# Mixer prologue: step factors of two chunks made in one pass, those of the other five one operation a slot

### What does this kernel compute?

```python
p = params.reshape(Bsz, T, N_HEADS, PARAM_DIM)
A = jax.nn.softplus(p[..., 0])
dt = jax.nn.sigmoid(p[..., 1])
S = 1.0 / (1.0 + dt * dt * A)
def step(carry, inp):
    ...
    z = s * (z - d * a * xs + d * bu)
    xs = xs + d * z
    y = jnp.einsum('bhn,bhnp->bhp', Ct, xs)
```

### What does the change do?

- The factors of chunks 0 and 1 (columns 0 to 239, `early`) are made before the local recurrence, by the same eight operations as before; those of chunks 2 to 6 (columns 240 to 839, `late`) are made one operation at the end of each of the first eight slots without tiles.
- ACT makes its exponentials and logarithms in two pieces, early and late.
- The temporary lies in `sg` and no longer in `xh`, and the two memsets of `xh` and `xinit` stand ahead of the wait for the parameters.
- POOL zeroes the second half of `kern` after `local_start(0)`, no longer before; a wait for it stands in ACT's `boundary`.

```diff
--- before.py
+++ after.py
@@ -549,7 +549,6 @@
         rows = sb("rows", [SEQ, STEPS, 2 + L])
         part_rows = sb("part_rows", [SEQ, 8, 2 + L - STEPS])
         unit_rows = sb("unit_rows", [SEQ, 2, L])
-        tmp_all = xh[:, :, :, :, :].rearrange("s o r k w -> s (o r k w)")[:, 0:TP]
         kern = sb("kern", [L, 2, SEQ, L])
         coef = sb("coef", [L, 2, 4, SEQ])
         phi_rhs = sb("phi_rhs", [SEQ, 2, 2, B])
@@ -564,6 +563,8 @@
         u = sb("u", [L, 2, DI])
         ud = sb("ud", [L, 2, DI])
         sg = sb("sg", [L, 4, DI])
+        tmp_all = sg[0:SEQ, :, :].rearrange("t k n -> t (k n)")[:, 0:TP]
+        early, late = slice(0, 2 * L), slice(2 * L, TP)
         sq = sb("sq", [L, 2, EP])
         rs = sb("rs", [L, 2, 2 * H])
         rn = sb("rn", [L, 2, 2 * H])
@@ -643,8 +644,7 @@
                 eng.memset(halo[:, :, :, :], 0.0).then_inc(s_mem, 1)
                 eng.memset(kern[:, 0, :, :], 0.0).then_inc(s_mem, 1)
                 eng.memset(state[:, :, :], 0.0).then_inc(s_mem, 1)
-                eng.memset(kern[:, 1, :, :], 0.0).then_inc(s_mem, 1)
-                eng.wait_ge(s_mem, 5)
+                eng.wait_ge(s_mem, 4)
                 eng.wait_ge(s_const, 16 * 12)
 
                 def local_start(lc):
@@ -752,22 +752,24 @@
                                       u[:, p, :].rearrange("t (h q) -> t h q", h=H),
                                       dskip[:, :].unsqueeze(2).to_broadcast([L, H, P]), ALU.mult).then_inc(e["ud"], 1)
 
-                eng.wait_ge(s_prep, 14)
+                eng.wait_ge(s_prep, 15)
                 settle(eng, sp.settled)
                 local_start(0)
+                eng.memset(kern[:, 1, :, :], 0.0).then_inc(s_mem, 1)
                 mixer_turns(eng, in_order((None, own_rows), (2, step), (2, norms), (2, weighted), (2, skipped), (0, halos), (None, units)),
                             lambda ci: None)
 
             @block.scalar
             def _(eng):
 
-                eng.wait_ge(s_prep, 4)
-                eng.activation(tmp_all, tmp_all, ACT.Exp, scale=-1.0).then_inc(s_alink, 1)
-                eng.wait_ge(s_alink, 1)
-                eng.activation(tmp_all, tmp_all, ACT.Ln, bias=1.0).then_inc(s_alink, 1)
-                eng.activation(d_all[:, 0:TP], d_all[:, 0:TP], ACT.Exp, scale=-1.0).then_inc(s_alink, 1)
+                for n, cols in enumerate((early, late)):
+                    eng.wait_ge(s_prep, 6 + n)
+                    eng.activation(tmp_all[:, cols], tmp_all[:, cols], ACT.Exp, scale=-1.0).then_inc(s_alink, 1)
+                    eng.activation(d_all[:, cols], d_all[:, cols], ACT.Exp, scale=-1.0).then_inc(s_alink, 1)
+                    eng.wait_ge(s_alink, 3 * n + 2)
+                    eng.activation(tmp_all[:, cols], tmp_all[:, cols], ACT.Ln, bias=1.0).then_inc(s_alink, 1)
                 eng.wait_ge(s_const, 16 * 12)
-                eng.wait_ge(s_mem, 5)
+                eng.wait_ge(s_mem, 4)
 
                 def masked(ci, b, p, i):
 
@@ -836,6 +838,7 @@
                                        b_s[a][0:rows_in, 0:(r1 - r0) * SEQ].rearrange("t (r s) -> t s r", s=SEQ), ACT.Copy).then_inc(s_kern, 1)
 
                 def boundary(ci):
+                    eng.wait_ge(s_mem, 5)
                     eng.wait_ge(s_ct, AHEAD + ci + 1)
                     eng.wait_ge(e["br"], done(ci * B - B - 1))
                     eng.activation(coef[:, bass.ds(ci % 2, 1), :, :].rearrange("t o q s -> t (o q) s"),
@@ -856,21 +859,42 @@
                 link(eng.memset(scalars[:, 3 * TP:], 0.0))
                 link(eng.memset(xinit[:, :, :], 0.0))
                 link(eng.memset(rows[:, :, :], 0.0))
-                eng.wait_ge(s_par, 16 * 2 * H)
-
-                link(eng.scalar_tensor_tensor(tmp_all, s_all[:, 0:TP], -1.0, s_all[:, 0:TP], ALU.mult, ALU.max))
-                eng.wait_ge(s_alink, 3)
-                sv, dv, nv = s_all[:, 0:TP], d_all[:, 0:TP], n_all[:, 0:TP]
-                link(eng.scalar_tensor_tensor(nv, sv, 0.0, tmp_all, ALU.max, ALU.add))
-                link(eng.tensor_scalar(dv, dv, 1.0, None, ALU.add))
-                link(eng.reciprocal(dv, dv))
-                link(eng.tensor_tensor(nv, nv, dv, ALU.mult))
-                link(eng.tensor_tensor(tmp_all, nv, dv, ALU.mult))
-                link(eng.tensor_scalar(tmp_all, tmp_all, 1.0, None, ALU.add))
-                link(eng.reciprocal(sv, tmp_all))
-                link(eng.scalar_tensor_tensor(nv, nv, -1.0, sv, ALU.mult, ALU.mult))
                 link(eng.memset(xh[:, :, :, :, :], 0.0))
                 link(eng.memset(xinit[:, :, 1:2], 1.0))
+                eng.wait_ge(s_par, 16 * 2 * H)
+
+                def factors(cols, part):
+
+                    sv, dv, nv, tv = s_all[:, cols], d_all[:, cols], n_all[:, cols], tmp_all[:, cols]
+                    if part == 0:
+                        return eng.scalar_tensor_tensor(nv, sv, 0.0, tv, ALU.max, ALU.add)
+                    if part == 1:
+                        return eng.tensor_scalar(dv, dv, 1.0, None, ALU.add)
+                    if part == 2:
+                        return eng.reciprocal(dv, dv)
+                    if part == 3:
+                        return eng.tensor_tensor(nv, nv, dv, ALU.mult)
+                    if part == 4:
+                        return eng.tensor_tensor(tv, nv, dv, ALU.mult)
+                    if part == 5:
+                        return eng.tensor_scalar(tv, tv, 1.0, None, ALU.add)
+                    if part == 6:
+                        return eng.reciprocal(sv, tv)
+                    return eng.scalar_tensor_tensor(nv, nv, -1.0, sv, ALU.mult, ALU.mult)
+
+                for cols in (early, late):
+                    link(eng.scalar_tensor_tensor(tmp_all[:, cols], s_all[:, cols], -1.0, s_all[:, cols], ALU.mult, ALU.max))
+                eng.wait_ge(s_alink, 3)
+                for part in range(8):
+                    link(factors(early, part))
+
+                def late_factors(n):
+                    if n == 0:
+                        eng.wait_ge(s_alink, 6)
+                    if n < 8:
+                        eng.wait_ge(s_prep, 15 + n)
+                        factors(late, n).then_inc(s_prep, 1)
+
                 eng.wait_ge(s_const, 16 * 12)
                 for k in range(2):
                     eng.tensor_scalar(wg[:, k, :], wg[:, k, :], n1[:, k:k + 1], None, ALU.mult).then_inc(s_w, 1)
@@ -1075,6 +1099,8 @@
                     other(3, skipped_in)
                     other(3, gating)
                     other(3, new_state)
+                    if tile(0) is None and kernel is not None:
+                        late_factors(2 * kernel[1] + kernel[2])
 
                 for r in range(STEPS):
                     for part in range(5):
```

### Where does the old version spend its time?

How to read it: one execution, slowest core, us unless ns; L and a number is a source line. 1 busy time by engine, 2 the same in 40 slices (tenths; PEclk the granted TensorE clock), 3 DMA queues, 4 the chain that set the end, 5 groups by cost and what they waited for, 6 DMA issues and landing times. The chain is left out here.

```text
span 3673.3 us, 64981 instructions
## 1 busy us (share of the span) xinstructions
PE 3174.4 (86%) x17496; PEld 2602.3 (71%) x17496; DVE 2188.7 (60%) x6880; ACT 1133.6 (31%) x3219; POOL 1878.3 (51%) x2517
## 2 busy tenths in 40 slices
PE   8966616999999999999986988898299999999998
PEld 8962215767676767676665888887188888888887
DVE  1124467878777777778652666666255555555554
ACT  0003313444343434344334555554011111111111
POOL 1004333666565656556442677777635445535544
PEclk9985557999999999999997999999599999999999
DMA  7655510001010101000003333332334344433333
GB/s 254 238 180 159 149 33 13 26 24 27 24 26 23 26 23 26 23 26 26 25 20 78 93 94 94 92 95 74 101 66 70 63 72 77 71 59 65 65 62 46
DMA packets 215626, 257.98 MB, mean 70 GB/s; under 512 B 44626, under 2 KB 192115, under 8 KB 214323
## 3 DMA queue, kind: packets, MB, share of 16 engines
q1 hardware_dynamic: 114241, 113.95, 11.7%
q0 software_dynamic: 51200, 64.02, 10.7%
q10 hardware_dynamic: 49937, 77.23, 6.0%
HBM read 116.77 MB, written 140.41 MB: 70 GB/s over the span
## 5 line engine op out<-in xcount | busy, mean ns | idle before, releaser
L1729 POOL DMA_INDIRECT out_rows<-ex_ans,ex_token x256 | 398.7, 1557 | 498.5 <-DVE ex_ans L1821 387.3
L1775 ACT ACTIVATE ex_sil<-ex_bank 128x512 f32<-128x512 f32 x256 | 153.2, 598 | 873.3 <-PE ex_bank L1848 873.3
L1860 PE MATMUL ex_bank<-ex_w,ex_ht 128*128 128x192 f32 x2048 | 342.9, 326 | 0.0
L1860 PEld LDWEIGHTS ex_bank<-ex_w,ex_ht 128*128 128x128 f32 x2048 | 336.0, 190 | 4.9
L1794 DVE TENSOR_TENSOR ex_ht<-ex_sil,ex_bank 128x512 f32<-128x512 f32 x256 | 174.5, 684 | 206.4 <-ACT ex_sil L1775 206.4
L727 POOL TENSOR_TENSOR mx_rn<-mx_rs,mx_half 120x12 f32<-120x12 f32 x112 | 283.4, 2530 | 21.2 <-POOL mx_rs L724 21.2
L992 DVE SCALAR_TENSOR_TENSOR mx_cv<-mx_vb,mx_cw,mx_cv 128x120 f32<-128x120 f32 x1008 | 290.4, 341 | 0.9
L1362 POOL DMA_INDIRECT slots<-ff_z,ff_sidx x224 | 227.0, 1013 | 92.7 <-issue 75.5
L1576 PE MATMUL ff_bank<-ff_w,ff_gt 128*120 128x192 f32 x1344 | 226.7, 329 | 0.0
L1576 PEld LDWEIGHTS ff_bank<-ff_w,ff_gt 128*120 128x120 f32 x1344 | 220.7, 185 | 0.3 <-ACT ff_gt L1403 0.2
L1848 PE MATMUL ex_bank<-ex_zt_low_rest,ex_w_head 128*128 128x512 f32 x512 | 208.1, 406 | 7.5 <-issue 7.5
(11 more groups left out here) (251 smaller groups left out, 7643.4 us busy)
## 6 DMA issues: line engine op xcount, KB each, us to landing
slots<-tk_empty ACTq DMA_DIRECT2D x8, 4224.0 KB, 14.2
ex_z<-slots SPq DMA_DIRECT2D x64, 528.0 KB, 4.3
nm_h<-h_rows SPq DMA_DIRECT2D x28, 360.0 KB, 4.2
x_rows<-nm_x ACTq DMA_DIRECT2D x28, 360.0 KB, 4.8
x_t<-nm_xts ACTq DMA_DIRECT2D x28, 360.0 KB, 5.2
mx_xts<-x_t SPq DMA_DIRECT2D x112, 90.0 KB, 2.4
mx_xin<-x_rows SPq DMA_DIRECT2D x112, 90.0 KB, 1.9
x_rows<-mx_x ACTq DMA_DIRECT2D x112, 90.0 KB, 1.8
```

Source lines behind the costliest of these rows:

```text
L1729: eng.indirect_dma_start(out=out[:, :], out_offset=IndirectOffsetOnAxis(ap=token[:, p, j:j + 1], axis=0), in_=ans[:, p, j, :], in_offset=N ...
L1775: eng.activation(sil[:, f % 2, :], bank[2 + 2 * (f % 2)][:, :], ACT.Silu).then_inc(e["silu"], 1)
L1860: ins = eng.matmul(o, ht[:, p, f, 128 * j:128 * j + 128], w2[:, px, f, :], start=(f == 0), stop=(f == NH - 1))
```

### What were the times without the change?

| | us |
|---|---|
| time, median of 3 runs | 3680.66 |
| lowest, highest run | 3675.89, 3685.44 |
| the profiled execution's own time | 3675.12 |
| its span | 3673.3 |
| PE busy in the span | 3174.4 (86%) |
| DVE busy | 2188.7 (60%) |
| ACT busy | 1133.6 (31%) |
| POOL busy | 1878.3 (51%) |

### What was expected?

The prediction took DVE, not TensorE, as the bound: its prologue chain counts one for one, and it limits the slots too. 24.6 us saved less 12 us returned gives 12.6 us less: 3668 us, between 3661 and 3676.

### Did it help?

New time over old: 0.9959, so close to no change.

| | before | after |
|---|---|---|
| time, median (runs) | 3678.90 us (10) | 3666.15 us (10) |
| lowest, highest | 3669.96, 3689.58 | 3653.91, 3670.36 |
| the profiled execution's own time | 3675.12 | 3654.26 |
| its span | 3673.3 | 3652.4 |

The ratio after to before is 0.9959, with a 95% interval of 0.9942 to 0.9977: 8.5 to 21.3 us faster, 15.1 us by the ratio itself and 12.75 us by the medians.

What follows compares the result with a forecast made beforehand.

Steps and rivals of the forecast that it cites:

- DVE's chain sets when everything later starts, one for one: Mixer's prologue: one chain on DVE sets when everything later starts, so its length is part of the total one for one.
- The tensor_scalar of 7.50 us was held by POOL's memset for 6.9 us: Prologue, L865: it ended as POOL's memset did, against 0.59 us for the same shape at L869; held some 6.9 us.
- The recurrence starts 24.6 us earlier: Prologue: the local recurrence starts near 490.0 instead of 514.64 us, a gain of 24.6 us.
- The late factors cost about 12 us: Slots without tiles: late operations on 600 columns cost, with issue, about 12 us on a DVE with nearly no idle time.
- The moved memset does no harm: POOL's moved memset of 9.69 us should not slow the two-input operations beside it, and ends before the recurrence does.
- The feared order: Moved memset holds the weights' second tensor_scalar 9.7 us and slows the recurrence as much; about 3687 us; slower: chance 0.04.
- The sum: Whole kernel: 24.6 us out of the chain less 12 us that come back, 12.6 us less.

### Why was the prediction right, and which step missed its size?

**The main cause.** The mixer's head became 14.34 us shorter (from POOL's first memset to the first transpose of the first chunk's boundary: 118.73 us before, 104.39 after), and nothing behind it shows an effect of the change. Most of this is not the deferral that gives the change its name. With only the second memset of `kern` moved behind the factors, the kernel before gained 6.81 us in the head. With that and everything else of the change but the split, it gained 12.74 us (transpose at 105.99 us). By the rows, the 5.9 us between the two are 4.5 us for the memset of `xh` (3.46 us, with a wait of 0.91 us ahead of it and a short memset behind), which now falls into DVE's wait for the parameters, and 1.4 us by which the factors start earlier, since ACT makes both exponentials before the logarithm and loads one table (1.28 us) less on the chain. The split itself, which defers the factors of five chunks, adds 1.60 us: it takes 11.28 us out of the prologue and puts 9.68 back into the slots. These shares hold in this order of steps: taken out of the changed kernel instead, the memset's move is worth 9.49 us.

**"DVE's chain sets when everything later starts, one for one": held.** With the late factors left out altogether, the head was 23.7 us shorter than before and the kernel 11.8 to 24.6 us faster; its median was 9.3 us below that of the kernel with the split undone, for a head 10.95 us shorter. The two profiled executions agree: behind the first chunk's first transpose they differ by 6.11 us in the chunk loop, which goes with the granted clock, and by 0.30 us the other way in all that follows. In the traces of all six kernels the first six chunks took 1146.6 to 1154.8 us and what follows them 1929.5 to 1935.7 us, in no order with the head's length.

**"The tensor_scalar of 7.50 us was held by POOL's memset for 6.9 us": held.** With the memset elsewhere it took 0.59 us. With the memset put back into the changed kernel, that kernel's first tensor_scalar, of 240 columns, took 11.44 us, from 482.34 us to the end of the second of two memsets in a row. The Trainium skill, on its page VectorE: DVE Perf Modes, section Mode 2×_2P, says that an fp32 operation with one tensor source in SBUF streams it through both read ports at twice the rate, and a tensor_tensor cannot. The traces agree on the rate: from 240 to 840 columns the tensor_scalar goes from 0.28 to 0.59 us, 0.52 ns a column, and the operations with two inputs from 0.40 to 1.03 us, 1.05 ns a column. The Trainium skill, on its page GPSIMD Engine Reference, section Key points, says that GpSimd contends with DVE instructions in a two-port mode or with two SBUF inputs. The traces agree on both, but not for every instruction of GpSimd: a memset held the first kind and not the second (a scalar_tensor_tensor of 840 columns with two inputs took 1.03 us beside a memset and 1.03 us without one), while beside a copy by GpSimd a tensor_tensor of 48 columns took 0.33 us instead of 0.21 us.

**"The recurrence starts 24.6 us earlier": held, 24.01 us measured within the mixer.** This came from shorter operations on fewer columns, a shorter hold of the tensor_scalar and the memset of `xh` moved. The pieces were a little off. The early two-input operations took 0.40 us and the reciprocals 1.65 us, not 0.3 and 1.55: scaling by columns leaves out a fixed part. The rows give it: 240, 600 and 840 columns took 0.40, 0.77 and 1.03 us, so 1.05 ns a column and 0.15 us fixed; a reciprocal took 1.65, 3.89 and 5.40 us, so 6.25 ns a column and again 0.15 us. The hold ended 0.13 us after the memset of `state` did, and the weights' scaling with POOL's copies took 1.46 us, not 1.35.

**"The late factors cost about 12 us": the step that missed its size.** These are the factors of chunks 2 to 6, 600 columns, one operation in each of eight slots. Together they made the stretch from the recurrence's start to the transpose 9.67 us longer. Their rows sum to 11.86 us, close to the predicted 11.56 us of operations, but the prediction added issue time to row lengths, where it had to take some off. The first late operation took 0.4 us of chain instead of 0.77, since DVE waits at that place for POOL's copies in any case (0.89 us before, 0.59 us after). The other seven cost 0.15 to 0.26 us less than their rows when the kernels are compared slot by slot: 3.73 and 3.70 us for the reciprocals of 3.89 us, 0.56 to 0.64 us for those with two inputs, 0.20 and 0.31 us for the tensor_scalars of 0.46 us. About 0.08 us of each is the overlap with the next row. Much of the rest is that DVE's small operations meet POOL's copies at other moments: beside a copy a two-input operation of 48 columns lasted 0.33 us before, and with no copy beside it 0.21 us after. The slot behind the eight came out 0.12 us shorter, with one of 80 columns at 0.24 us instead of 0.35 us beside a copy. A wait of 0.26 us in the last slot of before went away.

**"The moved memset does no harm": held.** It ran beside the local recurrence, whose 75 operations kept their lengths (the first took 0.18 us in both kernels, and the last of its fifteen steps started 18.12 us after the first, and 18.11 us in the kernel before). The feared order, in which it holds the second of the two tensor_scalars that scale the weights just ahead of the recurrence, did not come: the first of POOL's two copies ahead of it lasted from 489.04 to 489.63 us (0.59 us; the same copy took 0.20 us at 510.33 us), and the memset started at 489.79 us, after the scaling's end at 489.56 us.

**The sum.** 12.6 us were predicted and the traces give 14.34 us for the head: 0.6 us less than forecast came out of the prologue, and 2.3 us less than forecast came back. The runs, 12.75 us by medians and 8.5 to 21.3 by the interval, agree with both; they are too scattered to tell them apart, and that the medians lie so near 12.6 us is luck. The 20.9 us between the two profiled executions are no measure of the change, since 6.1 of them lie in chunks that took 188 to 190 us or 193 to 196 us according to the granted clock.

### What carries over to other kernels?

Before work is moved off a critical stretch, look whether the stretch that receives it is also bound by that engine: here 11.28 us saved cost 9.68 us again, and two memsets in better places and another order of ACT's functions gave 12.74 of the 14.34 us without any split. A short operation with a long row beside another engine's memset is a cheap find: compare it with the same shape elsewhere in the trace. When durations are scaled to another size, take two sizes to find the fixed part, and in a line of queued operations count each a little below its row (here 0.15 to 0.26 us below).

### What did the runs show of the hardware?

A one-input tensor_scalar on DVE waits through back-to-back memsets of GpSimd: 11.44 us for an operation of 0.28 us (the later tensor_scalar of the same shape), with no chance between the first memset and the second. Operations with two inputs kept their lengths beside a memset (1.03 us for 840 columns, with it and without), but not beside a copy by GpSimd, which reads as well as writes: a tensor_tensor of 48 columns lasted 0.33 us there and 0.21 us with no copy beside it. The memsets of `kern` took 9.69 to 9.70 us in all traces, beside a waiting DVE and beside a working one.

The granted clock goes with the scatter between executions of one program. Of the changed kernel's ten executions the three fastest (spans 3652.1 to 3652.4 us) had mean clocks of 0.916 to 0.919, and the three slowest (3667.3 to 3668.6 us) 0.912 to 0.913; the order is loose, as one of 3663.1 us also had 0.916. With such a scatter of 16 us, a change of 1.6 us can be read only from landmarks in the trace.
